# Graph layer with a similarity search: 17 adjacency tiles kept from the row-sum pass, and other lags for the z steps

## The edit

Seventeen tiles (i, k) above the diagonal, with k - i of 1, 2 or 3, are named KEPT. In the first pass each is loaded to a buffer of its own kind instead of the ring: the two buffers of the diagonal tiles, four in acc and four in zTL, each used until its region is written. When row block k is finished, TensorE multiplies them in the first pass, in float32; the second pass has 103 tiles instead of 120. An accumulation over a row block now stays open for longer, so it goes round six banks instead of two. In each row's stream the kept tiles come last among those above the diagonal. The z steps of the second pass get longer lags, but for the last of them.

The diff, cut to its core:

```diff
+        kept_z = sb("kept_z", [P, 4, TW], F32, second)
...
+        first_bank = [ab[0][:, :], ab[1][:, :], zz[1][:, 0:W], zz[1][:, W:ZP], zz[2][:, 0:W], zz[2][:, W:ZP]]
...
+        KEPT = ([(i, i + 1) for i in range(7)] + [(i, i + 2) for i in range(6)] +
+                [(i, i + 3) for i in range(4)])
+
         def stream(ib):
-            order, low, high = [], 0, ib + 1
+            kept = [k for k in range(C - 1, ib, -1) if (ib, k) in KEPT]
+            highs = [k for k in range(ib + 1, C) if (ib, k) not in KEPT] + kept
+            order, low = [], 0
...
@@ def first_order(ib)
             own = [(ib, jg) for jg in range(ib)]
             if ib:
-                own.insert(sum(jg < ib for jg in stream(ib)[0:5]), (ib - 1, ib - 1))
+                at_ = sum(jg < ib for jg in stream(ib)[0:5])
+                own.insert(at_, (ib - 1, ib - 1))
+                for i in range(ib - 1):
+                    if (i, ib - 1) in KEPT:
+                        at_ = at_ + (1 if ib < 6 else 2)
+                        own.insert(at_, (i, ib - 1))
             return own
...
+        close_at = [max([ib + 1] + [k + 1 for i, k in KEPT if i <= ib]) for ib in range(C)]
+        K0 = min(k for i in range(C) for k in range(i + 1, C) if (i, k) not in KEPT)
...
-        second_tiles = [(i, k) for i in SECOND for k in range(i + 1, C)]
+        second_tiles = [(i, k) for i in SECOND for k in range(i + 1, C) if (i, k) not in KEPT]
...
-        def z_at(m, lag):
-            return [q for q in range(C - 1) if z_from[q] + lag == m]
+        def z_at(m, lag, late):
+            return [q for q in range(C - 1) if z_from[q] + (late if q == C - 2 else lag) == m]
...
+        def kept_slot(b):
+            if b < 2:
+                return own_tile[:, b]
+            return acc[:, (b - 2) * TW:(b - 1) * TW] if b < 6 else kept_z[:, b - 6]
...
@@ SyncE, loads of the first pass
+                if n in kept_in:
+                    b, order = kept_in[n], kept_order[n]
+                    if order:
+                        free_first(kept_tiles[b][order - 1])
+                    sp.dma_start(tile1(n), src).then_inc(kept_loaded[b], 16)
...
@@ ScalarE
             def keep(ib):
-                act.wait_ge(used, used_at[place_of(ib, ib)] + 1)
-                act.activation(acc[:, ib * W:(ib + 1) * W], ab[ib % 2][:, :], ACT.Copy).then_inc(acc_copied, 1)
+                act.wait_ge(used, max(last_first[ib] + 1, used_under(2 + ib // JT)))
+                act.activation(acc[:, ib * W:(ib + 1) * W], first_bank[ib % 6], ACT.Copy).then_inc(acc_copied, 1)
...
-                for q in z_at(m, 8):
+                for q in z_at(m, 10, 8):
                     copy_sqt(q)
...
@@ VectorE (add_second at 2 and make_z at 4 as before)
-                for q in z_at(m, 6):
+                for q in z_at(m, 7, 6):
                     low_z(q)
                     split_sq(q)
...
@@ TensorE
-                if ib >= 2 and jg == 0:
-                    pe.wait_ge(acc_copied, ib - 1)
+                if ib >= 6 and jg == 0:
+                    pe.wait_ge(acc_copied, ib - 5)
...
-                for q in z_at(m, 1):
+                for q in z_at(m, 2, 1):
                     times_w1(q)
-                for q in z_at(m, 3):
+                for q in z_at(m, 4, 3):
                     turn_z(q)
-                for q in z_at(m, 5):
+                for q in z_at(m, 8, 5):
                     turn_sq(q)
```

More of the change, by code:

```diff
@@ L171, in gnn_kernel @@
         a_loaded = [sem(f"a_loaded{i}") for i in range(RB)]
-        own_loaded = [sem(f"own_loaded{i}") for i in range(2)]
+        kept_loaded = [sem(f"kept_loaded{i}") for i in range(10)]
         summed = sem("summed")
@@ L252, in stream @@
                 else:
-                    order.append(high)
-                    high += 1
+                    order.append(highs.pop(0))
             return order + [ib]
@@ L263, in first_order, with kept_until, used_under @@
             if ib:
-                own.insert(sum(jg < ib for jg in stream(ib)[0:5]), (ib - 1, ib - 1))
+                at_ = sum(jg < ib for jg in stream(ib)[0:5])
[4 more added lines that the diff above has]
+                        own.insert(at_, (i, ib - 1))
             return own
         N1 = C * C
-        RINGED = C * (C - 1)
         first_list = [pair for ib in range(C) for pair in first_order(ib)] + [(C - 1, C - 1)]
         used_at = {place_of(ib, jg): i for i, (ib, jg) in enumerate(first_list)}
+        last_first = {ib: i for i, (ib, jg) in enumerate(first_list)}
         FIRSTS = len(first_list)
+        close_at = [max([ib + 1] + [k + 1 for i, k in KEPT if i <= ib]) for ib in range(C)]
+        K0 = min(k for i in range(C) for k in range(i + 1, C) if (i, k) not in KEPT)
+        def kept_until(b):
+            if b < 2:
+                return C
+            if b < 6:
+                return close_at[JT * (b - 2)]
+            written = [k for k in range(JT * (b - 6) + 1, JT * (b - 6) + JT + 1) if K0 <= k < C]
+            return written[0] + 1 if written else C
+        kept_in, kept_order, kept_prev, kept_free = {}, {}, {}, [-1] * 10
+        kept_tiles = [[] for b in range(10)]
+        for n in range(N1):
+            ib, jg = n // C, stream(n // C)[n % C]
+            if jg == ib or (ib, jg) in KEPT:
+                fit = [b for b in range(10) if kept_free[b] <= ib and kept_until(b) > jg]
+                own = [b for b in fit if (b < 2) == (jg == ib)] or fit
+                b = min(own, key=lambda b: (kept_until(b), kept_free[b]))
+                kept_in[n], kept_order[n] = b, len(kept_tiles[b])
+                kept_tiles[b].append(n)
+                kept_free[b] = jg + 1
+        ring_tiles = [n for n in range(N1) if n not in kept_in]
+        turn = {n: c for c, n in enumerate(ring_tiles)}
+        RINGED = len(ring_tiles)
+        def used_under(b):
+            return max([used_at[n] + 1 for n in kept_tiles[b]], default=0)
         FOLD = 9
@@ L283, in gnn_kernel @@
         MOVED = {11: 7, 12: 8, 13: 9, 14: 10}
-        second_tiles = [(i, k) for i in SECOND for k in range(i + 1, C)]
+        second_tiles = [(i, k) for i in SECOND for k in range(i + 1, C) if (i, k) not in KEPT]
         SECONDS = len(second_tiles)
         last_second = {i: m for m, (i, k) in enumerate(second_tiles)}
+        first_second = {i: second_tiles.index((i, next(k for j, k in second_tiles if j == i))) for i in SECOND}
         ZS = [C - 1] + SECOND
@@ L293, in gnn_kernel, with in_slot @@
         PAIRS0 = [0, 1, 2, 3, 6, 7, 4, 5]
-        def z_at(m, lag):
-            return [q for q in range(C - 1) if z_from[q] + lag == m]
+        def z_at(m, lag, late):
+            return [q for q in range(C - 1) if z_from[q] + (late if q == C - 2 else lag) == m]
         def slot1(s):
             return ring1[:, s] if s < 4 else ring2[:, s - 4]
[L302 to L307, removed]
+        def kept_slot(b):
+            if b < 2:
+                return own_tile[:, b]
+            return acc[:, (b - 2) * TW:(b - 1) * TW] if b < 6 else kept_z[:, b - 6]
         def tile1(n):
-            return own_tile[:, n // C % 2] if n % C == C - 1 else slot1(turn(n) % RB)
+            return kept_slot(kept_in[n]) if n in kept_in else slot1(turn[n] % RB)
         def wait_loaded(engine, n):
-            if n % C == C - 1:
-                engine.wait_ge(own_loaded[n // C % 2], 16 * (n // C // 2) + 16)
-            else:
-                engine.wait_ge(a_loaded[turn(n) % RB], 16 * (turn(n) // RB) + 16)
+            if n in kept_in:
+                engine.wait_ge(kept_loaded[kept_in[n]], 16 * kept_order[n] + 16)
+            else:
+                engine.wait_ge(a_loaded[turn[n] % RB], 16 * (turn[n] // RB) + 16)
+        def in_slot(s):
+            return (RINGED - s + RB - 1) // RB
         def group_of(gi):
@@ L384, in _ @@
                 src = at[n // C, stream(n // C)[n % C]].rearrange("p r w -> p (r w)")
[L385 to L388, removed]
-                else:
-                    if turn(n) >= RB:
-                        free_first(ring_tile(turn(n) - RB))
-                    sp.dma_start(tile1(n), src).then_inc(a_loaded[turn(n) % RB], 16)
+                if n in kept_in:
+                    b, order = kept_in[n], kept_order[n]
+                    if order:
+                        free_first(kept_tiles[b][order - 1])
+                    sp.dma_start(tile1(n), src).then_inc(kept_loaded[b], 16)
+                else:
+                    if turn[n] >= RB:
+                        free_first(ring_tiles[turn[n] - RB])
+                    sp.dma_start(tile1(n), src).then_inc(a_loaded[turn[n] % RB], 16)
             for m, (i, k) in enumerate(second_tiles):
@@ L395, in _ @@
                 if m < 4:
-                    free_first(ring_tile(RINGED - RB + m))
+                    free_first(ring_tiles[(in_slot(s) - 1) * RB + s])
                 else:
@@ L483, in high_rows_of @@
                 act.wait_ge(hs_ready, ib + 1)
-                if ib >= 3:
```

(55 more changed lines are left out.)

## What the kernel has to compute

```python
def lap(A, x):
    d = 1.0 / jnp.sqrt(jnp.sum(A, axis=-1))
    return d[:, None] * (A @ (d[:, None] * x))

h = jnp.maximum(layernorm(x), 0.0)
z = leaky_relu(lap(A, h) @ W1 + b1, 0.1)
sq = jnp.sum(z * z, axis=-1)
d2 = jnp.maximum(sq[:, None] + sq[None, :] - 2.0 * (z @ z.T), 0.0)
S = jnp.exp(-jnp.sqrt(d2 + 1e-10) / 2.0)
S = keep the 4 largest of each row, 0 elsewhere
out = x + lap(S + A, h) @ W2 + b2
```

## Baseline

| | before |
|---|---|
| time, median of 3 | 2867.9 us (2858.12 to 2868.42) |
| profiled execution | 2860.76 us, its span 2858.9 us |
| TensorE (PE) busy | 2594.7 us, 91% of the span |
| VectorE (DVE) busy | 2510.4 us, 88% |
| ScalarE (ACT) busy | 1539.5 us, 54% |
| GpSimd (POOL) busy | 936.5 us, 33% |
| DMA | 710.66 MB, mean 249 GB/s |

### Its profile

One profiled execution on the slowest core, in us unless ns is written; L12 is line 12 of the kernel. 1 busy time (PEld: TensorE's weight loads), 2 busy tenths in 40 slices (PEclk: granted clock), 3 DMA queues, 4 the chain that ended last, 5 costly groups with the idle time before them and its releaser, 6 DMA issues. The chain is left out here.

```text
span 2858.9 us, 30044 instructions
## 1 busy us (share of the span) xinstructions
PE 2594.7 (91%) x10592; PEld 1800.5 (63%) x10592; DVE 2510.4 (88%) x1516; ACT 1539.5 (54%) x2292; POOL 936.5 (33%) x759
## 2 busy tenths in 40 slices
PE   1467899999999988898999999999999989999998
PEld 1234444444677766566777676777777757778887
DVE  7899999876788887999999999999999997788886
ACT  1211200001777766445666666666666647778886
POOL 0000000000000001002455555555555507888873
PEclk9678899999999999988999999999999999999999
DMA  9999999988798883001333333333233359999997
GB/s 402 421 421 419 422 418 418 382 338 296 280 340 329 325 302 137 14 0 57 105 123 109 115 114 117 107 107 128 100 125 102 118 174 378 374 367 395 399 393 271
DMA packets 152198, 710.66 MB, mean 249 GB/s; under 512 B 20688, under 2 KB 21072, under 8 KB 83440
## 3 DMA queue, kind: packets, MB, share of 16 engines
q1 hardware_dynamic: 137088, 671.15, 61.4%
q0 software_dynamic: 13264, 33.20, 3.4%
q10 hardware_dynamic: 1696, 4.39, 0.4%
HBM read 696.01 MB, written 12.60 MB: 248 GB/s over the span
## 5 line engine op out<-in xcount | busy, mean ns | idle before, releaser
L583 ACT ACTIVATE v<-zz 128x1024 f32<-128x1024 f32 x512 | 524.4, 1027 | 440.0 <-PE zz L1240 396.2
L766 POOL TENSOR_TENSOR itL<-ringS,itH 128x512 fp32r<-128x512 f32 x384 | 494.0, 1294 | 344.1 <-ACT itH L601 342.5
L1003 DVE MAX8 top<-v 128x8 f32<-128x8192 f32 x64 | 555.8, 8684 | 7.5 <-ACT v L583 7.4
L1009 DVE FIND_INDEX8 idx<-top,v 128x8 uint32<-128x8192 f32 x64 | 555.9, 8685 | 0.0
L1062 DVE TENSOR_TENSOR tL<-ringT,tH 128x1024 fp32r<-128x1024 f32 x300 | 370.8, 1275 | 95.2 <-ACT tH L659 90.8
L1238 PE MATMUL zz<-zTH 128*128 128x512 f32 x1024 | 436.2, 426 | 0.0
L1240 PE MATMUL zz<-zTH,zTL 128*128 128x512 f32 x1024 | 407.7, 398 | 0.0
L1239 PE MATMUL zz<-zTL,zTH 128*128 128x512 f32 x1024 | 405.5, 396 | 0.0
L829 POOL DMA_INDIRECT nbr<-hs_dram,I x256 | 343.6, 1342 | 92.2 <-issue 81.7
L927 DVE TENSOR_TENSOR sL<-v,sH 128x1024 fp32r<-128x1024 f32 x240 | 288.0, 1223 | 75.6 <-ACT sH L521 69.0
L659 ACT ACTIVATE tH<-ringT 128x1024 fp32r<-128x1024 f32 x300 | 309.8, 1055 | 81.1 <-PE ab L1305 32.3
(11 more groups left out here) (153 smaller groups left out, 3757.8 us busy)
## 6 DMA issues: line engine op xcount, KB each, us to landing
v<-adj_in SPq DMA_DIRECT2D x240, 1024.0 KB, 6.2
ringT<-adj_in SPq DMA_DIRECT2D x160, 1024.0 KB, 7.4
ring<-adj_in SPq DMA_DIRECT2D x120, 1024.0 KB, 14.7
ringS<-adj_in SPq DMA_DIRECT2D x384, 256.0 KB, 3.1
own_tile<-adj_in SPq DMA_DIRECT2D x16, 1024.0 KB, 11.3
v<-x_in ACTq DMA_DIRECT2D x8, 512.0 KB, 8.3
h_dram<-v POOLq DMA_DIRECT2D x8, 512.0 KB, 8.3
xr<-x_in SPq DMA_DIRECT2D x16, 256.0 KB, 6.1
```

What stands on the lines that cost most here:

```text
L583: act.activation(v[:, (t % 2) * N + p * ZP:(t % 2) * N + (p + 1) * ZP], zz[(t * NP + n) % 3][:, :], ACT.Copy).then_inc(v_copied, 1)
L766: pool.tensor_tensor(itL[:, i % HL], ringS[:, i % RS], itH[:, i % HL].bitcast(F32), ALU.subtract).then_inc(lo_ready, 1)
L1003: dve.max(top8[:, t % BLK], v[:, (t % 2) * N:(t % 2 + 1) * N]).then_inc(maxed, 1)
L1009: dve.max_index(idx8[:, t % BLK], top8[:, t % BLK], v[:, (t % 2) * N:(t % 2 + 1) * N]).then_inc(top_found, 1)
```

## Measured

Change in run time: -1.5%.

| | before | after |
|---|---|---|
| time, median | 2867.2 us | 2821.9 us |
| ratio | | 0.9845 (95% interval 0.9822 to 0.9869) |
| profiled execution, its span | 2860.8 us, 2858.9 us | 2824.0 us, 2822.2 us |

A forecast was written before the change was run, and what follows sets the result against it. It took TensorE to bound the kernel where the 17 multiplications leave, in the second pass. 48 us for fewer tiles plus 10 for lags less 8 in the first pass: 50 us off about 2864, hence 2814 us, 8 in 10 between 2796 and 2840.

The forecast's parts named there:

- Seventeen tiles fewer in the second pass: Second pass, bound by TensorE: 17 tiles fewer at 2.8 us each take 48 us off the path.
- Longer lags: Second pass: longer lags of the z steps remove about half of 22.5 us of TensorE idle, 10 us more.
- half of the listed idle would go: Second pass: of the 22.5 us TensorE idles ahead of z steps, about half goes, 10 us.
- the row blocks of one to three tiles would hand some back: Near the second pass's end: lags span several such short rows, which may return some of the 10 us; no size given.
- Seventeen multiplications vanish into TensorE's idle time in the early rows, and the clock rises: First pass, row blocks 2 to 8: most of 60 us vanishes into 79 us of idle; busier TensorE gets more clock.
- The first pass pays 8 us: First pass: 8 us charged for TensorE backlog carried to its end, where TensorE is already the limit from 500 us.
- The way to the slower side: First pass: clock stays 0.8 early, TensorE lags, slots free late, whole 60 us passes on: 2876 us; chance of slower 0.06.

## Review

### Why the sum held although two of its terms were wrong

The main cause of the outcome: the second pass got 77 us shorter (398.1 to 321.0 us from its first to its last multiplication), 48 us of it by 17 tiles fewer and 29 us by the longer lags, and the first pass took back 40 us, about 33 of them because loads waited for their buffers at the head of the load queue. The forecast put the two passes at 58 and 8 us. Its net, 50 us, is near the measured 45 us (37 us by the traces) by luck: both were too small, by 19 and by 32 us.

- **Seventeen tiles fewer in the second pass, 2.8 us each, 48 us.** Right. With the tiles moved and the lags left as they were, the second pass took 46.4 us less, 2.7 us a tile; with the new lags in both kernels, 47.7 us less (368.7 against 321.0), 2.8 us a tile.
- **Longer lags, 10 us.** Mis-sized: with the new lags alone put into the kernel before, the second pass took 29.4 us less and the time fell to 2834.3 us (ratio 0.9900, 0.9868 to 0.9931). The step that failed was the guess that half of the listed idle would go. It also started from a stretch of 330 us, with 22.5 us of idle, when the whole pass had 31.3 us of it ahead of the z steps; it fell to 3.3 us in the change. Each of these stops was short (at most 1.7 us) and all but one of 1.3 us were ended by VectorE finishing the step before, so one tile more of distance, about 3 us, or two ahead of the transpose of the norms, was enough for nearly all of them. About 24 us of the 29.4 are listed idle time; the other 5 to 6 us are less busy time of TensorE (366.9 to 360.7 us with the lags alone), and why is not shown. The forecast that the row blocks of one to three tiles would hand some back was right, but only about 4 us of new idle is listed.
- **Seventeen multiplications vanish into TensorE's idle time in the early rows, and the clock rises.** Right, once the loads do not wait. With all 17 multiplications, but without the waits of the loads, the first pass was 6.9 us longer than before; with 13 of them 0.8 us. The granted clock at 300 to 400 us was 0.83 before, 0.88 in the change, and 0.98 with the 17 multiplications and free loads: TensorE was busy for 96 us instead of 91 there in the last of these and stood at the lower of its two levels (1.2 and 2.4 GHz) less often.
- **The first pass pays 8 us.** Mis-sized, 39.8 us measured. The step that failed is that only TensorE's time was charged, which did cost about that much, at most 6.9 us; the loads' waits were put at nothing. The ten buffers of the kept and the diagonal tiles do not suffice for 17: by the program's order, eight of the 17 tiles are loaded into a buffer whose last tile is multiplied in the very row block in which the load is due, and in each of the row blocks 2 to 6 one such load held up the queue. That multiplication needs the scaled rows of the row block just finished, while the load queue already runs ahead of VectorE. So the load waits for 16 to 29 us at the head of an in-order queue, though loads behind it could go (after the longest wait three of them started within 1.4 us), and the DMA share falls from 1.01 to about 0.9. With no buffer refilled in the row block that still reads it, and all 17 multiplications left in, 32.9 us of the 39.8 came back and the kernel took 2794.2 us; four of those multiplications read finished rows of h in place of their tiles, whose share that output lacks. A real kernel without these waits, with 13 tiles kept, took 2801.3 us, some 20 us less than the change.
- **The way to the slower side** was told as TensorE falling behind at a low clock until slots come free late. Late slots there were, but not from a TensorE that lacks time: it idled 47, 17 and 12 us in the windows from 100 to 400 us.

So the change is two changes. The lags by themselves gain 1.0%. The moved tiles by themselves gain nothing that can be measured (ratio 0.9996, 0.9976 to 1.0016): in the trace the longer first pass gives back 35.6 of the 46.4 us. By the traces the two add up: the two passes together got 37.3 us shorter in the change, 27.7 us with the lags alone and 10.8 us with the tiles alone. By the times they gain 45 us together, against 29.7 and 1.4 us by themselves; the remainder of some 14 us is left open. A trace is one execution; the ten times with the tiles alone spread over 22 us, the longest at a granted clock of 0.959 (2874.6 us) and the shortest at 0.964 (2852.7 us), and what follows the second pass, which no run changed, took from 1733 to 1752 us in the traces.

### What to carry to other kernels

A buffer taken from dead memory costs more than its room: ask when it comes free against when the in-order load queue reaches its next load, because a load that waits holds up every load behind it, and a pass that runs at full transfer rate, as this one did, does not make the loss good. What decides is not the silence of the load queue but whether enough loads are under way to outlast it: with 13 tiles kept it was silent for 19 us with 8.4 tiles (21 us of transfers) under way, and the transfers went on; in the change it was silent for 16 to 29 us with 4.6 to 6.6 tiles (12 to 16 us) under way, and they ran out. Taking fewer tiles, so that no buffer is refilled in the step that still reads it, was worth more than the four tiles given up: some 20 us. The Trainium skill, "Perfetto Trace Analysis", section "Optimization Strategy", reads a gap that repeats on the engine that should be saturated as a hint at too few buffers; this trace agrees, with an empty DMA queue of 2.7 to 6.6 us in each of five row blocks.

### What was not expected of the hardware

VectorE's additions need 2.29 us a tile and the DMA engines 2.5 us (1 MB at 419 GB/s), so a stand-still in the load queue has hardly anything to catch up with: the 34 us of transfer time lost in 100 to 400 us showed up whole in the 39.8 us. And a busier TensorE went with a higher clock: in the window of 300 to 400 us it was busy for 96 us with 13 tiles kept and for 91 us before, at a granted clock of 0.93 against 0.83.
